# Projections of an attention layer: q and k as three f32r passes over the whole array, v as whole 128-row blocks

## Chip, cores and metric
One core of one Trainium2 chip. The metric is the time of one execution in microseconds, the median of several runs.

## The reference
Two transformer layers over x of shape (2, 1024, 128), f32. Layer 0 is causal attention with one head and a top-1 mixture of experts; layer 1 is this, and the change is in its attention part:

```python
q = shape(x @ Wq)          # B, 16 heads, 1024, 64
k = shape(x @ Wk)
v = shape(x @ Wv)
scores = jnp.einsum('bhqd,bhkd->bhqk', q, k)
...
weights = jax.nn.softmax(scores + position_bias, axis=-1)
context = jnp.einsum('bhqk,bhkd->bhqd', weights, v)
...
return context @ Wo        # then x = x + ga * this, and the feed-forward part
```

The x that goes in is the layer-normed, scaled and shifted activation, called h below. B = 2, S = 1024, H = 16 heads of DK = 64.

## The kernel before, in words
One instruction stream per engine: TensorE (PE), VectorE (DVE), ScalarE (ACT), GpSimd (POOL) and SyncE (SP, which issues DMAs). They wait for each other through named events, `ev("name")`. The order on each engine is written out by hand.

The attention of layer 1 works on pairs of heads. A unit u is one batch of one pair: 8 pairs by 2 batches, UNITS = 16. Each unit has TB = 8 tiles of 128 query rows, so there are TILES = 128 tiles. All engines go through slots n, from -2 to past 127. In slot n, `pe_slot` (L442) issues in this order:

- scores of tile n + 2 (`pe_scores`, L356): twelve f32r matmuls, three passes over high and low parts of q and k for two heads and two halves of the keys; 64 rows of the array by 128 columns;
- the first turn of tile n (`pe_turn`, L376): transposes of 64 by 64 blocks of the exponentials;
- a middle block (`middle`, L253). In most slots it is a chunk of the next unit's projections (`pe_chunk`, L323). A unit has six chunks: q and k twice each and v twice, each 512 of the 1024 rows. Units 2 to 15 have them in slots 0, 1, 2, 3, 5 and 7, unit 1 in slots 1, 2, 3, 4, 5 and 7 of the slots of the unit before. In the last unit the middle block is, in four slots, four (once one) 128 by 128 transposes of feed-forward weights (`pe_weights`, L429), and there is none in the others;
- half of the values of two tiles (`pe_values`, L394): f32 matmuls on 128 rows by 64 columns of the array, one half of the columns for each head;
- the second turn of tile n;
- in every second slot the output projection (`pe_wo`, L410).

A chunk of q or k is two f32 matmuls, one per head of the pair: 64 columns of weights each, 512 moving columns of hT (the transposed h, 128 partitions by 2048 columns). For q the columns are read backwards, because the bias strips are laid out so. A chunk of v is eight f32 matmuls, on halves of 64 rows of h. The result lies in the PSUM bank MI (unit 0: in four banks in turn). ACT copies it out (`act_chunk`), POOL makes high and low f32r parts of q and k (`pool_chunk`; in unit 0 ACT and DVE do that). Each f32 matmul appears as two records in the profile, an f32r matmul or a transpose as one.

DVE adds the bias and takes the row minimum straight from the score banks (`dve_biased`, L506), and copies the turned block out of PSUM for the second head (`dve_turned`); ACT does the exponentials (`act_exp`) and the first head's copy. POOL adds the results to x (`pool_add`). SP loads the weights of a pair (`load_weights`, into `wpair`) one pair ahead.

The loop is entered out of layer 0's experts. Their results come back by sixteen gathers. DVE scales and adds each quarter (`gathered(q)`), takes its variance (`quarter_variance`), and normalizes it (`quarter_rows`, `norm_scaled`). PE turns the quarter (`turn_rows(2, k)`, L1128), and ACT writes it into hT with scale and shift (`norm_out`, L736, an Identity). Batch 0 goes by quarters, and the chunks of unit 0 follow each quarter. Batch 1 is normalized as one (`norm_rows(2, (1,))`, L1034), and PE turns it (`turn_rows(2, 2)`, `(2, 3)`) between slots 0 and 1. The first chunk of unit 1, in slot 1, needs it.

The feed-forward part at the end has its own f32r splits (`masked`, `lowrank`, `w_parts`) and reads the same hT, written anew.

Of the kernel before, what the change touches and what calls it, by code (L numbers as in the profile page):

```python
# [22 lines left out]
P = 128  # L23
# [6 lines left out]
N = B * S  # L30
# [34 lines left out]
def build(nc, rel_hot, L0_attn_x, L0_attn_Wq, L0_attn_bq, L0_attn_Wk, L0_attn_bk, L0_attn_Wv, L0_attn_bv,  # L65
# [4 lines left out]
    with ExitStack() as ctx:  # L70
# [15 lines left out]


        x = sb("x", [P, NT, D])
        masked = sb("masked", [P, 2, 2, 512], F32R)


        with nc.sbuf_tensor("arena", [P, 8 * N], F32) as arena:
# [19 lines left out]
        qk = (qk0, qk1)  # L112
        V1 = sb("V1", [P, 2, TB, P])
        wpair = sb("wpair", [P, 2, 3, P])
        lowrank = sb("lowrank", [P, 2, 512], F32R)
        strips = sb("strips", [P, 2, 2, STRIP])
        Rsb = sb("Rsb", [P, 1, P])
        nmax = sb("nmax", [P, 2 * RING])
# [33 lines left out]
        bob = part(flat, 26 * P, D)  # L152
        gbb = part(flat, 27 * P, E)
        h_ffn = [qk0[:, 0:2, :].rearrange("p a n -> p (a n)"), qk0[:, 2:4, :].rearrange("p a n -> p (a n)")]

        passes = ((0, 0), (1, 0), (0, 1))

# [85 lines left out]
        def slots_of(u):  # L243

            return second_slots if u == 1 else chunk_slots
# [32 lines left out]
        def act_chunk(act, u, c):  # L278

            kind, q = chunk_of(u, c)  # L280
            act.wait_ge(ev("proj_full"), 2 * (6 * u + c + 1))
            if kind == "v":
                if u >= 2:
                    act.wait_ge(ev("pv_done"), 4 * (u - 1))
                act.copy(V1[:, u % 2, 4 * q:4 * q + 4, :].rearrange("p t d -> p (t d)"), chunk_bank(u, c)).then_inc(ev("high_out"), 1)
                return
            sign = -1.0 if kind == "q" else 1.0
            if u == 0:
                act.mul(qk[0][:, 0 if kind == "q" else 2, q * CK:(q + 1) * CK], chunk_bank(u, c), sign).then_inc(ev("high_out"), 1)
                return  # L290

            if 4 * u + c >= 6:
                act.wait_ge(ev("low_out"), 4 * u + c - 1)
            act.mul(raw_qk[:, c % 2, :], chunk_bank(u, c), sign).then_inc(ev("high_out"), 1)  # L294
# [28 lines left out]
        def pe_chunk(pe, u, c):  # L323

            kind, q = chunk_of(u, c)
            b, p = u % B, u // B
            if c == 0 and b == 0:
                pe.wait_ge(ev("ld_pair"), 48 * p + 48)
            if c == 0 and u == 1:
                pe.wait_ge(ev("hT_ready"), 12)  # L330
                pe.wait_ge(ev("low_out"), 4)
            bank = chunk_bank(u, c)

            if u == 0:
                if c >= 4:
                    pe.wait_ge(ev("low_out"), c - 3)
            else:
                n = (u - 1) * TB + slots_of(u)[c]
                pe.wait_ge(ev("high_out"), 6 * u + c)
                if n >= 5:  # L340
                    pe.wait_ge(ev("woB_out"), (n - 5) // 2 + 1)
            rhs = hT[:, b * S + q * CK:b * S + (q + 1) * CK]
            if kind == "q":
                rhs = bass.AP(hT, b * S + S - 1 - q * CK, [[N, P], [-1, CK]])
            for t in range(4 if kind == "v" else 1):
                for r in range(2):
                    mine = slice(r * DK, (r + 1) * DK)
                    if kind == "v":
                        at = b * S + (4 * q + t) * P + r * DK
                        ins = pe.matmul(bank[mine, t * P:(t + 1) * P], hT[:, at:at + DK], wpair[:, p % 2, 2, :], start=True, stop=True)  # L350
                    else:
                        ins = pe.matmul(bank[mine, :], wpair[:, p % 2, "qk".index(kind), mine], rhs, start=True, stop=True)  # L352
                    if t == 3 or kind != "v":
                        ins.then_inc(ev("proj_full"), 1)

        def pe_scores(pe, n):  # L356

# [193 lines left out]
        def pool_add(pool, g):  # L551
# [6 lines left out]
            pool.wait_ge(ev("woA_out"), g + 1)  # L558
            pool.tensor_tensor(x[:, t0:t0 + 2, :], x[:, t0:t0 + 2, :], wo_out[:, g % 2, 0, :, :], ALU.add).then_inc(ev("x_added"), 1)  # L559

        def pool_slot(pool, n):
            if n >= 5 and n % 2 == 1:
                pool_add(pool, (n - 5) // 2)
            what, a, c = middle(n)
            if what == "chunk":
                pool_chunk(pool, a, c)


        block = ctx.enter_context(nc.Block())
# [3 lines left out]
        def _(sp):  # L573
# [44 lines left out]
            for p in range(1, PAIRS):  # L618

                if p >= 2:  # L620
                    sp.wait_ge(ev("proj_full"), 24 * (p - 1))
                load_weights(sp, p)
                sp.wait_ge(ev("nmax_done"), 2 * B * TB * p)
                if p + 1 < PAIRS:
                    load_strips(sp, p + 1)
# [19 lines left out]
        def _(pool):  # L645
# [39 lines left out]
            for t in range(NT):  # L685
                pool.indirect_dma_start(slots_in, bass.IndirectOffsetOnAxis(ap=slot_s[:, t:t + 1], axis=0),
                                        tmp2[:, t, :], None).then_inc(ev("scattered"), 16)

            pool.wait_ge(ev("slots_stored"), 16 * E)
            for t in range(NT):  # L690
                pool.indirect_dma_start(tmp1[:, t, :], None, slots_out,
                                        bass.IndirectOffsetOnAxis(ap=slot_g[:, t:t + 1], axis=0)).then_inc(ev("gathered%d" % (t // 4)), 16)

            for n in range(-2, TILES + 4):
                pool_slot(pool, n)

# [15 lines left out]
        def _(act):  # L712
# [13 lines left out]
            def norm_out(n, batches=(0, 1), halves=(0, 1)):  # L726

                layer, m = n // 2, 2 * (n % 2)
                if n == 0:
                    act.wait_ge(ev("modc_ready"), 2)  # L730
                for k in [2 * b + half for b in batches for half in halves]:
                    act.wait_ge(ev("h_turned"), 4 * n + k + 1)
                    dst = hT[:, k * 512:(k + 1) * 512]
                    if n == 2:
                        dst = bass.AP(hT, reversed_block(k) * 512 + 511, [[N, P], [-1, 512]])
                    act.activation(dst, rows_bank(n, k), ACT.Identity,  # L736
                                   scale=modc[:, layer, m + 1, k // 2:k // 2 + 1],
                                   bias=modc[:, layer, m, k // 2:k // 2 + 1]).then_inc(ev("hT_ready"), 1)

            norm_roots(0)  # L740
            for k in range(4):
# [66 lines left out]
            for k in range(4):  # L808
                act.wait_ge(ev("low_full"), k + 1)
                if k >= 1:  # L810
                    act.wait_ge(ev("masked"), 2 * k)
                act.copy(lowrank[:, 0, :], MI[:, :]).then_inc(ev("low_ready"), 1)
                for j in range(2):
                    for c in range(FC):
                        n = k * 8 + j * FC + c
                        act.wait_ge(ev("inter_full"), n + 1)
                        if k >= 1 and j == 0 and c == 0:
                            act.wait_ge(ev("y_full"), k)
                        act.activation(act_r[:, j, c, :], four_sc[n % 4], ACT.Relu,  # L819
                                       bias=cols[:, C_BI + c:C_BI + c + 1]).then_inc(ev("relu_out"), 1)  # L820
# [3 lines left out]
        def _(dve):  # L824
# [189 lines left out]
            def quarter_rows(q):  # L1014

                dve.wait_ge(ev("root_quarter"), q + 1)
                norm_scaled(quarter(q))

            gathered(0)
            quarter_variance(0)  # L1020
            quarter_rows(0)
            gathered(1)
            quarter_variance(1)
            quarter_rows(1)
            for c in range(2):
                dve_chunk(dve, 0, c)
            gathered(2)
            for c in range(3, 5):
                dve_chunk(dve, 0, c)
            gathered(3)  # L1030
            norm_variance(2, 1)
            dve_slot(dve, -2)
            dve_slot(dve, -1)
            norm_rows(2, (1,))  # L1034
            for n in range(TILES + 4):
                dve_slot(dve, n)
                if n == TILES - 1:
                    norm_stats(3, (0,))
                    norm_rows(3, (0,))
# [32 lines left out]
            spread(0)  # L1072
            for k in range(4):
                dve.wait_ge(ev("low_ready"), k + 1)
                tt(lowrank[:, 1, :], MI[:, :], lowrank[:, 0, :].bitcast(F32), ALU.subtract).then_inc(ev("low_split"), 1)
                dve.wait_ge(ev("low_split"), k + 1)
                for j in range(2):
                    dve.wait_ge(ev("mask_full"), 2 * k + j + 1)
                    if k >= 1:
                        dve.wait_ge(ev("inter_full"), 8 * k)  # L1080
                    tt(masked[:, j, 0, :], PT[j][:, :], lowrank[:, 0, :].bitcast(F32), ALU.mult)
                    tt(masked[:, j, 1, :], PT[j][:, :], lowrank[:, 1, :].bitcast(F32), ALU.mult).then_inc(ev("masked"), 1)
                if k + 1 < 4:
                    spread(k + 1)
                if k >= 1:
# [8 lines left out]
        def _(pe):  # L1094
# [170 lines left out]
            pe.wait_ge(ev("gelu_out"), E * FC)  # L1265
            pe.wait_ge(ev("gathered0"), 16 * 4)
            turn_rows(2, 0)
            pe.wait_ge(ev("hT_ready"), 9)
            for c in range(3):
                pe_chunk(pe, 0, c)  # L1270
            turn_rows(2, 1)
            pe.wait_ge(ev("hT_ready"), 10)
            pe_chunk(pe, 0, 3)
            pe_chunk(pe, 0, 4)
            pe_slot(pe, -2)
# [5 lines left out]
            pe.wait_ge(ev("low_out"), 4)  # L1281
            turn_rows(2, 2)
            turn_rows(2, 3)
            for n in range(1, TILES + 3):
                pe_slot(pe, n)
            for b in range(B):
# [84 lines left out]
```

## Time and profile before
| | |
|---|---|
| time, median of 3 runs | 1024.79 us (1021.4 to 1026.01) |
| time of the profiled execution | 1024.79 us |
| its span, first to last instruction | 1022.8 us |
| mean granted TensorE clock | 0.958 |
| PE busy | 927.2 us (91%) |
| PE weight loads busy | 673.5 us (66%) |
| DVE busy | 667.0 us (65%) |
| ACT busy | 587.1 us (57%) |
| POOL busy | 269.7 us (26%) |

PE is an engine whose matmuls are pipelined: the ends of its records are modelled, and a block's end overlaps the start of the next. So the starts are to be compared. The weight loads (PEld) lie under the matmuls. The clock is a share of the full 2.4 GHz.

### The profile page before, as it was taken

To read this page: it belongs to the slowest core of one execution; us is meant where nothing else is said; L and a number is where in the kernel's file an instruction comes from. 1 tells how busy PE (TensorE), PEld (TensorE's weight loads), DVE (VectorE), ACT (ScalarE), POOL (GpSimd) and SP (SyncE) were. 2 spreads that over 40 slices of the span, in tenths; PEclk is the share of its full clock that TensorE was granted. 3 is DMA by queue.
4 is the path that set the end of the run, shared out by engine and by line. 5 is a ranking of instruction groups with operands and counts; after the bars stand their busy time and mean duration, and the time that the engine had idled before them with its cause. 6 is when DMAs were issued, how large, how long until landed. Compare 5 with 4: busy or idle time off the path is not lost. (4 is left out here: it accounts for less than half of the span.)

```text
span 1022.8 us, 25157 instructions
## 1 busy us (share of the span) xinstructions
PE 927.2 (91%) x10278; PEld 673.5 (66%) x10278; DVE 667.0 (65%) x1350; ACT 587.1 (57%) x976; POOL 269.7 (26%) x314
## 2 busy tenths in 40 slices
PE   7888439558999999999999999999999999997897
PEld 6466327435767677676676776767677776765686
DVE  6267501177777777777776777777777777775665
ACT  2543204237667667667766766766676676671343
POOL 1100540231242332423234142231423324113200
PEclk9999759878999999999999999999999999997999
DMA  8301231110002002000100200200020020000000
GB/s 259 114 1 47 116 95 31 52 29 1 2 1 87 2 2 87 2 2 30 60 2 2 87 2 2 87 1 3 2 87 3 1 39 2 1 3 1 1 21 21
DMA packets 27125, 35.46 MB, mean 35 GB/s; under 512 B 6042, under 2 KB 21716, under 8 KB 26836
## 3 DMA queue, kind: packets, MB, share of 16 engines
q1 hardware_dynamic: 25988, 31.76, 9.3%
q0 software_dynamic: 1024, 2.10, 0.7%
q8 instruction: 82, 1.34, 0.5%
q14 instruction: 31, 0.25, 0.1%
HBM read 28.48 MB, written 5.37 MB: 33 GB/s over the span
## 5 line engine op out<-in xcount | busy, mean ns | idle before, releaser
L515 DVE CUSTOM_DVE_ANT_0 soft<-SC,strips 128x1024 f32<-128x1024 f32 x256 | 303.3, 1222 | 17.9 <-PE SC L371 17.9
L481 ACT ACTIVATE soft<-soft,nmax 128x1024 f32<-128x1024 f32 x256 | 293.9, 1149 | 3.2 <-DVE nmax L515 3.2
L523 DVE COPY PTs<-PT 128x1024 f32<-128x1024 f32 x128 | 156.7, 1225 | 176.3 <-PE PT L389 176.3
L405 PE MATMUL CX<-PTs,V 128*64 128x256 f32 x2048 | 246.5, 383 | 5.7 <-DVE wo_out L532 4.3
L473 ACT COPY PTs<-PT 128x1024 f32<-128x1024 f32 x128 | 129.7, 1013 | 212.3 <-PE PT L389 212.3
L371 PE MATMUL SC<-qk 64*128 64x512 f32 x1536 | 211.7, 408 | 7.3 <-DVE nmax L515 6.5
L389 PEld LDWEIGHTS PT<-ident,soft 64*128 64x128 f32 x4096 | 155.9, 139 | 86.0 <-issue 71.5
L405 PEld LDWEIGHTS CX<-PTs,V 128*64 128x64 f32 x2048 | 143.8, 138 | 98.2 <-issue 36.8
L389 PE MATMUL PT<-ident,soft 64*128 64x64 f32 x4096 | 180.0, 227 | 3.8 <-DVE PTs L523 2.4
L371 PEld LDWEIGHTS SC<-qk 64*128 64x128 f32 x1536 | 137.1, 188 | 32.2 <-issue 4.9
L556 POOL TENSOR_TENSOR x<-x,wo_out 128x256 f32<-128x256 f32 x64 | 47.3, 739 | 263.2 <-DVE wo_out L532 263.2
L318 POOL CAST qk<-raw_qk 128x512 fp32r<-128x512 f32 x60 | 36.8, 613 | 243.7 <-ACT raw_qk L294 243.7
L320 POOL TENSOR_TENSOR qk<-raw_qk,qk 128x512 fp32r<-128x512 f32 x60 | 77.5, 1292 | 4.8
L352 PE MATMUL MI<-hT,wpair 128*64 128x512 f32 x244 | 65.8, 618 | 0.9 <-ACT hT L736 0.9
L784 ACT ACTIVATE probsT<-SC,cols 128x384 f32<-128x384 f32 x32 | 18.6, 580 | 53.8 <-PE SC L1251 52.2
L481 ACT ACTIVATION_READ_ACCUMULATOR soft<-soft,nmax 128x1 f32 x256 | 49.2, 192 | 0.0
L559 POOL TENSOR_TENSOR x<-x,wo_out 128x256 f32<-128x256 f32 x64 | 47.1, 735 | 5.0
L424 PE MATMUL CX<-wog,ctxs 64*128 64x128 f32 x256 | 42.9, 288 | 0.5 <-ACT ctxs L504 0.5
L424 PE MATMUL MI<-wog,ctxs 64*128 64x128 f32 x256 | 42.9, 288 | 0.0
L1101 PE MATMUL SC<-ident 128*128 128x128 f32 x110 | 17.0, 310 | 24.8 <-DMA slots_in<-probsT,arena 24.8
L819 ACT ACTIVATE probsT<-SC,cols 128x512 f32<-128x512 f32 x32 | 21.8, 690 | 28.1 <-PE SC L1333 28.0
L424 PEld LDWEIGHTS CX<-wog,ctxs 64*128 64x128 f32 x256 | 34.3, 192 | 1.7 <-ACT ctxs L504 1.3
(226 smaller groups left out, 977.9 us busy)
## 6 DMA issues: line engine op xcount, KB each, us to landing
strips<-bias_vec SPq DMA_DIRECT2D x8, 1920.0 KB, 7.0
arena<-in_L_ffn_w SPq DMA_DIRECT2D x1, 2048.0 KB, 10.1
slots_in<-arena SPq DMA_DIRECT2D x1, 1536.0 KB, 9.1
arena<-slots_in SPq DMA_DIRECT2D x8, 192.0 KB, 3.7
slots_out<-arena SPq DMA_DIRECT2D x8, 192.0 KB, 2.0
x<-in_L_attn_x SPq DMA_DIRECT2D x2, 512.0 KB, 4.8
out<-x SPq DMA_DIRECT2D x4, 256.0 KB, 2.3
arena<-in_L_wmod SPq DMA_DIRECT2D x2, 384.0 KB, 5.5
```

The costliest lines, as they stand in the source:

```text
L320: pool.tensor_tensor(qk[u % 2][:, k + 1, at], raw_qk[:, c % 2, :], qk[u % 2][:, k, at].bitcast(F32), ALU.subtract).then_inc(ev("low_out"), 1)
L352: ins = pe.matmul(bank[mine, :], wpair[:, p % 2, "qk".index(kind), mine], rhs, start=True, stop=True)
L371: ins = pe.matmul(SC[hd][:, k * CK:(k + 1) * CK], qk[u % 2][mine, qp, i * P:(i + 1) * P], qk[u % 2][mine, kp, k * CK:(k + 1) * CK], start= ...
L389: ins = pe.transpose(PT[r][:, t * DK:(t + 1) * DK], soft[mine, n % RING, hd, t * P:(t + 1) * P], ident[mine, mine])
L405: ins = pe.matmul(CX[hd * DK:(hd + 1) * DK, 0:2 * P], V1[:, vb, t, hd * DK:(hd + 1) * DK], PTs[:, g % 2, hd, t, :], start=(t == 0), stop=( ...
L424: ins = pe.matmul(dst, ctxs[mine, g % 4, t * P:(t + 1) * P], wog[mine, u % B, u // B, :], start=(hd == 1 or (g == GROUPS - 1 and t == 0)), ...
L473: act.copy(turned_out(n, 0), turned_in(0)).then_inc(ev("ptA_out"), 1)
L481: act.activation(soft[:, n % RING, hd, :], soft[:, n % RING, hd, :], ACT.Exp, bias=nmax[:, j:j + 1], scale=-1.0, accum_out=rsum[:, hd, n % ...
L515: dve.tensor_tensor_reduce(soft[:, n % RING, hd, :], SC[hd][:, :], strips[:, u // B % 2, hd, i * P:i * P + S], 1.0, 3.4e38, ALU.add, ALU.m ...
L523: dve.tensor_copy(turned_out(n, 1), turned_in(1)).then_inc(ev("ptB_out"), 1)
L556: pool.tensor_tensor(x[:, t0:t0 + 2, :], x[:, t0:t0 + 2, :], wo_out[:, g % 2, 1, :, :], ALU.add).then_inc(ev("x_half"), 1)
L559: pool.tensor_tensor(x[:, t0:t0 + 2, :], x[:, t0:t0 + 2, :], wo_out[:, g % 2, 0, :, :], ALU.add).then_inc(ev("x_added"), 1)
```

## The change
q and k chunks become three f32r matmuls over all 128 columns of weights (both heads at once): high h with high weights, low h with high weights, high h with low weights. v chunks become four f32 matmuls on 128 rows of h each. For this:

- h is split into `h_high` and `h_low` when it is written: ACT makes the high part behind each of the four Identities; DVE the low part of blocks 0 and 1, POOL of blocks 2 and 3;
- POOL splits the q and k weights of each pair into `wsplit` (`pool_split`): pair 0 before the gathers, the others in slot 4 of the pair before;
- PE waits for `h_split` 1 and 2 ahead of the chunks of unit 0, for `h_split` 4 ahead of slot 1, and for `w_split` in the first chunk of each pair;
- DVE normalizes batch 1 before `dve_slot(-1)` instead of after it;
- `masked` and `lowrank` of the feed-forward part now lie in the memory of `h_low` and `h_high`;
- `proj_full` counts once per chunk instead of twice.

```diff
-            for t in range(4 if kind == "v" else 1):
-                for r in range(2):
-                    mine = slice(r * DK, (r + 1) * DK)
-                    if kind == "v":
-                        at = b * S + (4 * q + t) * P + r * DK
-                        ins = pe.matmul(bank[mine, t * P:(t + 1) * P], hT[:, at:at + DK], wpair[:, p % 2, 2, :], start=True, stop=True)
-                    else:
-                        ins = pe.matmul(bank[mine, :], wpair[:, p % 2, "qk".index(kind), mine], rhs, start=True, stop=True)
-                    if t == 3 or kind != "v":
-                        ins.then_inc(ev("proj_full"), 1)
+            if kind == "v":
+                for t in range(4):
+                    ins = pe.matmul(bank[:, t * P:(t + 1) * P], hT[:, b * S + (4 * q + t) * P:b * S + (4 * q + t + 1) * P], wpair[:, p % 2, 2, :], start=True, stop=True)
+            else:
+
+                for n, (hp, wp) in enumerate(((0, 0), (1, 0), (0, 1))):
+                    rhs = h_parts[hp][:, b * S + q * CK:b * S + (q + 1) * CK]
+                    if kind == "q":
+                        rhs = bass.AP(h_parts[hp], b * S + S - 1 - q * CK, [[N, P], [-1, CK]])
+                    ins = pe.matmul(bank, wsplit[:, p % 2, wp, "qk".index(kind), :], rhs, start=(n == 0), stop=(n == 2))
+            ins.then_inc(ev("proj_full"), 1)
...
+        def pool_split(pool, p):
+
+            pool.wait_ge(ev("ld_pair"), 48 * p + 48)
+            pool.tensor_copy(wsplit[:, p % 2, 0, :, :], wpair[:, p % 2, 0:2, :]).then_inc(ev("w_high"), 1)
+            pool.wait_ge(ev("w_high"), p + 1)
+            pool.tensor_tensor(wsplit[:, p % 2, 1, :, :], wpair[:, p % 2, 0:2, :], wsplit[:, p % 2, 0, :, :].bitcast(F32),
+                               ALU.subtract).then_inc(ev("w_split"), 1)
...
+            if n % (B * TB) == 4 and n // (B * TB) + 1 < PAIRS:
+                pool_split(pool, n // (B * TB) + 1)
...
+            for k in range(2, 4):
+                pool.wait_ge(ev("h_high"), k + 1)
+                at = slice(reversed_block(k) * 512, (reversed_block(k) + 1) * 512)
+                pool.tensor_tensor(h_low[:, at], hT[:, at], h_high[:, at].bitcast(F32), ALU.subtract).then_inc(ev("h_split"), 1)
             for n in range(-2, TILES + 4):
                 pool_slot(pool, n)
...
+                    if n == 2:
+
+                        act.wait_ge(ev("hT_ready"), 4 * n + k + 1)
+                        at = slice(reversed_block(k) * 512, (reversed_block(k) + 1) * 512)
+                        act.copy(h_high[:, at], hT[:, at]).then_inc(ev("h_high"), 1)
...
+            def split_h(k):
+
+                at = slice(reversed_block(k) * 512, (reversed_block(k) + 1) * 512)
+                dve.wait_ge(ev("h_high"), k + 1)
+                tt(h_low[:, at], hT[:, at], h_high[:, at].bitcast(F32), ALU.subtract).then_inc(ev("h_split"), 1)
+
             gathered(0)
             quarter_variance(0)
             quarter_rows(0)
             gathered(1)
             quarter_variance(1)
+            split_h(0)
             quarter_rows(1)
             for c in range(2):
                 dve_chunk(dve, 0, c)
             gathered(2)
+            split_h(1)
             for c in range(3, 5):
                 dve_chunk(dve, 0, c)
             gathered(3)
             norm_variance(2, 1)
             dve_slot(dve, -2)
-            dve_slot(dve, -1)
             norm_rows(2, (1,))
-            for n in range(TILES + 4):
+            for n in range(-1, TILES + 4):
                 dve_slot(dve, n)
...
             turn_rows(2, 0)
-            pe.wait_ge(ev("hT_ready"), 9)
+            pe.wait_ge(ev("h_split"), 1)
             for c in range(3):
                 pe_chunk(pe, 0, c)
             turn_rows(2, 1)
-            pe.wait_ge(ev("hT_ready"), 10)
+            pe.wait_ge(ev("h_split"), 2)
             pe_chunk(pe, 0, 3)
...
             turn_rows(2, 2)
             turn_rows(2, 3)
+            pe.wait_ge(ev("h_split"), 4)
             for n in range(1, TILES + 3):
                 pe_slot(pe, n)
```

## Rows read from the trace of the kernel before

**Rows 1.** The page's slices of the span: busy tenths of PE, and its granted clock

```profile
PE   7888439558999999999999999999999999997897
PEclk9999759878999999999999999999999999997999
```

**Rows 2.** Stage table, the loop: window, length, then busy us of PE, PEld, DVE, ACT, POOL; clock

```profile
250.00:912.00 662.00, 662.00 (x8528) 467.18 (x8528) 482.71 (x791) 459.90 (x763) 200.37 (x238) 1.00 0.07 23
```

**Rows 3.** Timeline of PE in four slots: start us, duration us, line, operation, output<-inputs

```profile
709.00 1.09 PE L350 MATMUL MI<-wpair,hT 128*64 128x128 f32 x16
709.92 1.90 PE L405 MATMUL CX<-PTs,V 128*64 128x256 f32 x16
711.75 0.71 PE L389 MATMUL PT<-ident,soft 64*128 64x64 f32 x16
...
714.55 1.08 PE L352 MATMUL MI<-hT,wpair 128*64 128x512 f32 x4
715.46 1.90 PE L405 MATMUL CX<-PTs,V 128*64 128x256 f32 x16
717.28 0.72 PE L389 MATMUL PT<-ident,soft 64*128 64x64 f32 x16
...
888.58 0.66 PE L439 MATMUL MI<-ident,strips 128*128 128x128 f32 x4
...
891.04 0.71 PE L389 MATMUL PT<-ident,soft 64*128 64x64 f32 x16
...
899.33 1.95 PE L405 MATMUL CX<-PTs,V 128*64 128x256 f32 x16
901.20 0.71 PE L389 MATMUL PT<-ident,soft 64*128 64x64 f32 x16
```

**Rows 4.** Timeline of PE in the feed-forward stage, where its blocks use the full array

```profile
965.63 5.72 PE L1333 MATMUL SC<-masked,w_parts 128*128 128x512 f32 x24 [1.16 <-DVE masked L1082]
971.18 1.02 PE L1310 MATMUL MI<-hT,strips 128*128 128x512 f32 x2
972.04 1.04 PE L1318 MATMUL PT<-ident,strips 128*128 128x128 f32 x8
972.91 3.78 PE L1343 MATMUL CX<-strips,probsT 128*128 128x128 f32 x32
976.45 3.00 PE L1299 MATMUL SC<-qk,w_parts 128*128 128x512 f32 x12
```

**Rows 5.** Groups by line and form: busy us, mean ns of one (two weight loads, one of POOL)

```profile
L1333 PEld LDWEIGHTS SC<-masked,w_parts 128*128 128x128 f32 x96 | 18.0, 188 | 5.2 <-DVE masked L1082 1.4
L1343 PEld LDWEIGHTS CX<-strips,probsT 128*128 128x128 f32 x128 | 14.6, 192 | 2.0 <-DVE probsT L1089 1.9
L439 PEld LDWEIGHTS MI<-ident,strips 128*128 128x128 f32 x12 | 1.3, 141 | 0.2
L320 POOL TENSOR_TENSOR qk<-raw_qk,qk 128x512 fp32r<-128x512 f32 x60 | 77.5, 1292 | 4.8
```

**Rows 6.** Timeline of the entrance to the loop, 208 to 246 us; idle time and its releaser in brackets

```profile
210.93 3.68 PE L352 MATMUL PT<-hT,wpair 128*64 128x512 f32 x8 [0.87 <-ACT hT L736]
...
211.95 0.17 DVE L1011 TENSOR_SCALAR st<-mv 128x4 f32<-128x4 f32 x1
...
214.39 1.92 PE L350 MATMUL CX<-wpair,hT 128*64 128x128 f32 x16
...
227.50 2.93 PE L371 MATMUL SC<-qk 64*128 64x512 f32 x12 [4.08 <-DVE nmax L515]
...
230.44 1.22 DVE L515 CUSTOM_DVE_ANT_0 soft<-SC,strips 128x1024 f32<-128x1024 f32 x1 [3.08 <-PE SC L371]
...
232.73 0.20 DVE L862 RECIPROCAL st<-st 128x8 f32<-128x8 f32 x1
...
235.87 1.22 DVE L515 CUSTOM_DVE_ANT_0 soft<-SC,strips 128x1024 f32<-128x1024 f32 x1
...
239.79 2.16 PE L371 MATMUL SC<-qk 64*128 64x512 f32 x12
```

More of the change, by code:

```diff
@@ L88, in build @@
         x = sb("x", [P, NT, D])
-        masked = sb("masked", [P, 2, 2, 512], F32R)
+        h_high = sb("h_high", [P, N], F32R)
+        h_low = sb("h_low", [P, N], F32R)
+        h_parts = (h_high, h_low)
         with nc.sbuf_tensor("arena", [P, 8 * N], F32) as arena:
@@ L114, in build @@
         wpair = sb("wpair", [P, 2, 3, P])
-        lowrank = sb("lowrank", [P, 2, 512], F32R)
+        wsplit = sb("wsplit", [P, 2, 2, 2, P], F32R)
         strips = sb("strips", [P, 2, 2, STRIP])
@@ L154, in build @@
         h_ffn = [qk0[:, 0:2, :].rearrange("p a n -> p (a n)"), qk0[:, 2:4, :].rearrange("p a n -> p (a n)")]
+        lowrank = [part(h_high, 0, 512), part(h_high, 512, 512)]
+        masked = h_low[:, :].rearrange("p (j a n) -> p j a n", j=2, a=2)
         passes = ((0, 0), (1, 0), (0, 1))
@@ L280, in act_chunk @@
             kind, q = chunk_of(u, c)
-            act.wait_ge(ev("proj_full"), 2 * (6 * u + c + 1))
+            act.wait_ge(ev("proj_full"), 6 * u + c + 1)
             if kind == "v":
@@ L327, in pe_chunk @@
             if c == 0 and b == 0:
[L328 to L331, printed above, removed]
+                pe.wait_ge(ev("w_split"), p + 1)
             bank = chunk_bank(u, c)
@@ L338, in pe_chunk @@
                 n = (u - 1) * TB + slots_of(u)[c]
+                if u == 1 and c == 0:
+                    pe.wait_ge(ev("low_out"), 4)
                 pe.wait_ge(ev("high_out"), 6 * u + c)
@@ L341, in pe_chunk @@
                     pe.wait_ge(ev("woB_out"), (n - 5) // 2 + 1)
-            rhs = hT[:, b * S + q * CK:b * S + (q + 1) * CK]
-            if kind == "q":
-                rhs = bass.AP(hT, b * S + S - 1 - q * CK, [[N, P], [-1, CK]])
-            for t in range(4 if kind == "v" else 1):
-                for r in range(2):
-                    mine = slice(r * DK, (r + 1) * DK)
-                    if kind == "v":
-                        at = b * S + (4 * q + t) * P + r * DK
-                        ins = pe.matmul(bank[mine, t * P:(t + 1) * P], hT[:, at:at + DK], wpair[:, p % 2, 2, :], start=True, stop=True)
-                    else:
-                        ins = pe.matmul(bank[mine, :], wpair[:, p % 2, "qk".index(kind), mine], rhs, start=True, stop=True)
-                    if t == 3 or kind != "v":
-                        ins.then_inc(ev("proj_full"), 1)
+            if kind == "v":
[8 more added lines that the diff above has]
+            ins.then_inc(ev("proj_full"), 1)
         def pe_scores(pe, n):
@@ L620, in _ @@
                 if p >= 2:
-                    sp.wait_ge(ev("proj_full"), 24 * (p - 1))
+                    sp.wait_ge(ev("proj_full"), 12 * (p - 1))
                 load_weights(sp, p)
@@ L687, in _ @@
                                         tmp2[:, t, :], None).then_inc(ev("scattered"), 16)
+            pool_split(pool, 0)
             pool.wait_ge(ev("slots_stored"), 16 * E)
@@ L811, in _ @@
                     act.wait_ge(ev("masked"), 2 * k)
-                act.copy(lowrank[:, 0, :], MI[:, :]).then_inc(ev("low_ready"), 1)
+                act.copy(lowrank[0], MI[:, :]).then_inc(ev("low_ready"), 1)
                 for j in range(2):
@@ L1074, in _ @@
                 dve.wait_ge(ev("low_ready"), k + 1)
-                tt(lowrank[:, 1, :], MI[:, :], lowrank[:, 0, :].bitcast(F32), ALU.subtract).then_inc(ev("low_split"), 1)
+                tt(lowrank[1], MI[:, :], lowrank[0].bitcast(F32), ALU.subtract).then_inc(ev("low_split"), 1)
                 dve.wait_ge(ev("low_split"), k + 1)
@@ L1080, in _ @@
                         dve.wait_ge(ev("inter_full"), 8 * k)
-                    tt(masked[:, j, 0, :], PT[j][:, :], lowrank[:, 0, :].bitcast(F32), ALU.mult)
-                    tt(masked[:, j, 1, :], PT[j][:, :], lowrank[:, 1, :].bitcast(F32), ALU.mult).then_inc(ev("masked"), 1)
+                    tt(masked[:, j, 0, :], PT[j][:, :], lowrank[0].bitcast(F32), ALU.mult)
+                    tt(masked[:, j, 1, :], PT[j][:, :], lowrank[1].bitcast(F32), ALU.mult).then_inc(ev("masked"), 1)
                 if k + 1 < 4:
```

## The prediction
> **What bounds the kernel now.** Start with the slices of the page [rows 1]: PE is at nine tenths or more in nearly all, and its granted clock is at its full level from the eleventh slice to near the end. The stage from 250 to 912 us [rows 2] shows the same in numbers: PE is busy in 662.00 of 662.00 us at a clock of 1.00, while DVE, ACT and POOL are busy in 483, 460 and 200. So in the attention loop one only has to count PE's own work, and whatever PE spends more or less moves the end one for one.
>
> The timeline of PE [rows 3] splits a slot. A block's cost is the distance from its start to the next block's start, since the ends overlap. In a slot without a chunk the values start at 899.33 and the second turn at 901.20: 1.87 us. With a k chunk of L352 it is 714.55, 715.46, 717.28: chunk and values together 2.73, so the chunk adds 0.86. With a v chunk of L350 it is 709.00, 709.92, 711.75: 2.75, so it adds 0.88. Of the 60 q and k chunks and 30 v chunks of units 1 to 15, all but the first show these numbers within 0.02 us.
>
> The other place where the change works is the entrance to the loop, 208 to 246 us [rows 6]. There PE waits for DVE and ACT in gaps of 4.08 and 0.87 us, and the same scores take 2.93 us behind a gap and 1.64 in the loop.
>
> **The loop: what a chunk costs after.** A q or k chunk becomes three f32r matmuls with 128 weights columns and 512 moving columns. The trace has that very shape in the last stage [rows 4]: 24 of L1333 take 971.18 - 965.63 = 5.55 us, 0.231 each, weights changed each time; three are 0.69. A v chunk becomes four f32 matmuls 128x128 by 128, two records each: 32 records of L1343 take 976.45 - 972.91 = 3.54, 0.111 each; eight are 0.89, where the halves now need 0.92.
>
> By that alone q and k would gain. But both chunks now stand between a turn block (64 by 64) and values (128 by 64), which share their array shape with the old chunks and not with the new ones. The last unit shows what a full-array block in this place does: L439, four f32 transposes, sits exactly there [rows 3]. From its start at 888.58 to the second turn at 891.04 are 2.46 us. Eight transposes of the same shape back to back, L1318, take 972.91 - 972.04 = 0.87 [rows 4], so four are 0.435. What is left is 2.025 against 1.87 without a block: changing to the full array and back costs 0.155 us in each slot. (The Trainium skill, TensorEngine Tiling (Array Packing), section Key Properties, says that changing the tiling mode, not only the tile, drains the engine. The trace agrees: 0.155 us. By the rule a chunk in a third mode pays this each time; without it the loop would come out as in the second rival.)
>
> So, from chunk start to second turn: q or k 0.69 + 2.025 = 2.72 instead of 2.73, -0.01 x 60 = -0.6 us; v 0.89 + 2.025 = 2.91 instead of 2.75, +0.16 x 30 = +4.8. **Loop: +4.2 us.** The bounds: the price of the change of shape could be nil and the hand-over as good as from chunk to values now (1.83 rather than 1.87); then q and k give 0.69 + 1.83 = 2.52, -0.21 x 60, and v 0.89 + 1.83 = 2.72, -0.03 x 30, together -13.5. Or the first weight load is in the open: a f32r or f32 one takes 188 to 192 ns, one of a transpose 141 [rows 5], so 0.05 more in each of 90 chunks, +8.7 in all. I take the middle value, since L439 stands in the very place. (The Trainium skill, TensorE: Matmul & The Clock Gate, section on a matmul of 512 columns, measures 215.7 ns start to start, without weights changed; with that an estimate for the loop would be 2.8 us lower.)
>
> The q chunk reads its moving operand backwards. It does so now too, but at f32, where 512 columns take 0.43 us per record (L1310 [rows 4]); no row shows f32r backwards. Lower bound: as forwards, 0. Upper: half rate, 0.69 more in 30 chunks, +21. I take 0, since q and k chunks cost the same today.
>
> pool_split adds two operations per pair to POOL, 256 columns wide. L320 does 512 columns in 1.29 us [rows 5], so both are about 1 us, in slot 4 of a pair, twelve slots before slot 16 and four before the chunk that uses them at slot 8. Behind them in POOL's queue stands pool_add, whose result DVE's dve_wo of two groups later waits for. POOL is busy 200 of 662 us. Nothing. The weights of the pair were loaded some six slots before; if a load were late, PE would stop at slot 8. The first pool_split lies in the stage in which POOL waits for the experts' rows anyway. SP's one wait only counts the same events by halves.
>
> **The entrance, step by step** [rows 6].
> (a) Chunk 0 starts at 210.93 as soon as hT's block is written. Now ACT also copies 512 columns (0.58 us, as its copy of L285 does) and DVE subtracts as many (0.69, as its addition of L1001). But DVE has first to finish quarter_variance(1), 212.12; the copy is done by then. So PE starts at about 212.95: +2.0. quarter_rows(1), behind it on DVE, starts 0.5 later, which still is before PE needs it.
> (b) Three chunks at the low clock: two took 214.39 - 210.93 = 3.46, now 6 x 0.46 = 2.77; v 1.86, now 8 x 0.222 = 1.78. -0.8, so turn_rows(2, 1) is at +1.2.
> (c) Behind its Identity again copy and subtraction, with two hand-overs 1.4: chunk 3 at +2.6; the chunk itself gives 0.2 back: scores(0), which wait for its low part, at +2.4.
> (d) DVE does gathered(3), the variance and the biased scores of tile 0 in one stretch after chunk 4's low part (from 220.77 to 227.4), and scores(1) wait for them: still +2.4.
> (e) norm_rows(2, 1) now stands before the biased scores of tile 1. It takes 235.87 - 232.73 = 3.1 us and falls into the 3.08 us in which DVE waits for scores(1): +0.1, scores(2) at 235.5. In exchange the biased scores of tile 2 no longer wait for it, and begin at 237.5, +1.6.
> (f) ACT's copy of turn(0, 0) now comes at 238.3 to 239.3, and its exps of tile 2 behind it end at 241.6; before, the Identities followed them at 239.42. Then Identity, copy, Identity, copy, 0.66, 0.6, 0.66, 0.6. POOL subtracts block 2 from 243.1 and block 3 from 244.5, 1.28 each, to 245.8. PE's new wait for four splits stands ahead of slot 1, so it holds scores(3), turn(1, 0), the chunk, turn(1, 1) and, through them, DVE and ACT. Before, scores(3) ran at 239.79, under the Identities. **+6.0 us.** The chunk itself is no earlier for this: turn(1, 1) waits for ACT's copy. Bounds: +4, if DVE and ACT run closer than I sum; +9, if PE's 3.5 us of idleness lower the clock for the next blocks as after the 4.08 us gap at 227.50, where scores took 2.93 us rather than 1.64.
>
> masked and lowrank at the end only change place; same operations and no new waits. The tail stays.
>
> **Sum.** The profiled execution took 1024.79 us, which is also the median of the runs shown; its span is 1022.8. 1024.79 + 4.2 + 6.0 = 1035.0.
>
> **The rivals.**
> 1. Forecast, both steps: 1035. 64%.
> 2. The array changes shape for free, or the f32r matmuls overlap it: loop -13.5, entrance +6.0: 1017.3. For it: the work per q or k chunk falls from 0.86 to 0.69. Against: L439's three blocks, all dearer than their work by about 0.15. It ends faster; the balance is even where the price is 0.09 us a chunk instead of 0.155. 11%.
> 3. The entrance is hidden, because ACT and DVE catch up what PE lost in the first slots, +1 rather than +6, or the loop price lies near 0.1: 1027 to 1030. Against: PE has no gaps afterwards in which it could catch up. 17%.
> 4. f32r backwards is slow: 1056. For it only that no row shows it. 5%. The remaining 3% is a wait I don't see, on either side.
>
> A measurement of this kernel tells about 0.5% (5 us) from no change. Slower by more than that: rival 1, rival 4 and a little of 3, 73%. Within: most of 3 and the weak side of 2, 17%. Faster: 10%. The range for 8 in 10 runs from 1022 to 1045: the forecast with both steps' bounds (+4 and +9 at the entrance, up to +8.7 in the loop), rival 3, and the nearer part of rival 2.
>
> **What would show it.** Start to start in the loop: q and k chunk 0.85 and the values behind 1.87; v chunk 1.04. If instead they are 0.69 and 0.89, rival 2 holds; q near 1.5 with k at 0.85 is rival 4. At the entrance: chunk 0 near 213.0, scores(3) near 245.8, with PE idle for some 3.5 us before them. The q and k numbers matter most: 0.1 us there is 6 us of time, and it would make the prediction wrong by itself.

## The result

The changed kernel takes 1039.67 us, the median of 6 runs (1037.82 to 1042.87), against 1023.62 us (1021.4 to 1026.01) before. The ratio is 1.0163, with a 95% interval of 1.0140 to 1.0186: slower by 16 us. Its profiled execution took 1039.06 us, with a span of 1037.3.

The timeline of PE in the changed kernel, one v slot, one slot without a chunk and one k slot, answers to [rows 3]:

```profile
712.32 1.16 PE L347 MATMUL MI<-wpair,hT 128*128 128x128 f32 x8
713.41 1.95 PE L406 MATMUL CX<-PTs,V 128*64 128x256 f32 x16
715.29 0.71 PE L390 MATMUL PT<-ident,soft 64*128 64x64 f32 x16
...
718.09 1.95 PE L406 MATMUL CX<-PTs,V 128*64 128x256 f32 x16
719.97 0.71 PE L390 MATMUL PT<-ident,soft 64*128 64x64 f32 x16
...
254.71 0.50 PE L354 MATMUL MI<-h_high,wsplit 128*128 128x512 f32 x1
255.04 0.40 PE L354 MATMUL MI<-h_low,wsplit 128*128 128x512 f32 x1
255.28 0.40 PE L354 MATMUL MI<-h_high,wsplit 128*128 128x512 f32 x1
255.60 1.95 PE L406 MATMUL CX<-PTs,V 128*64 128x256 f32 x16
257.48 0.71 PE L390 MATMUL PT<-ident,soft 64*128 64x64 f32 x16
```

A q slot, whose moving columns are read backwards, starts its chunk and its values here:

```profile
260.28 0.50 PE L354 MATMUL MI<-h_high,wsplit 128*128 128x512 f32 x1
...
261.18 1.95 PE L406 MATMUL CX<-PTs,V 128*64 128x256 f32 x16
```

A v chunk now takes 1.09 us to the start of the values, and these take 1.88: 2.97 instead of 2.75. A k chunk takes 0.89, a q chunk 0.90, and the values 1.88: 2.77 to 2.78 instead of 2.73. The slot without a chunk is as before, and its values take 1.88 too; behind the old chunks they took 1.83 (709.92 to 711.75 [rows 3]). The loop's stage, which answers to [rows 2], still has PE busy all the time at full clock; so these differences go into the time whole:

```profile
258.00:918.00 660.00, 660.00 (x8096) 472.91 (x8092) 474.73 (x778) 452.75 (x751) 206.67 (x250) 1.00 0.07 23
```

The entrance answers to [rows 6]. PE in the changed kernel:

```profile
212.98 0.80 PE L354 MATMUL PT<-h_high,wsplit 128*128 128x512 f32 x1 [2.84 <-DVE h_low L1045]
...
220.72 0.80 PE L354 MATMUL MI<-h_high,wsplit 128*128 128x512 f32 x1 [2.92 <-DVE h_low L1045]
...
223.78 1.66 PE L372 MATMUL SC<-qk 64*128 64x512 f32 x12
...
231.04 2.93 PE L372 MATMUL SC<-qk 64*128 64x512 f32 x12 [4.52 <-DVE nmax L516]
236.41 2.09 PE L372 MATMUL SC<-qk 64*128 64x512 f32 x12 [2.44 <-DVE nmax L516]
...
246.93 2.93 PE L372 MATMUL SC<-qk 64*128 64x512 f32 x12 [3.33 <-POOL h_low L710]
...
252.43 1.65 PE L372 MATMUL SC<-qk 64*128 64x512 f32 x12
```

Scores(3) start at 246.93 instead of 239.79, and scores(4), the first of the next slot, at 252.43 instead of 244.51.

Single profiles of one version differ by some microseconds before and after the attention, where hardly anything is changed. So the table cuts each profile into four stages by starts on PE: up to the turn of quarter 0 (208.97 before), from there to scores(4) (the entrance), from there to the last scores (the loop), and the rest.

| kernel | to the turn | entrance | loop | rest |
|---|---|---|---|---|
| before | 208.97 | 35.54 | 667.83 | 110.46 |
| changed | 209.05 | 43.38 | 676.34 | 108.53 |
| changed, again | 212.13 | 44.01 | 676.16 | 110.50 |
| v in halves | 211.81 | 44.02 | 669.77 | 110.40 |
| late wait | 211.98 | 39.41 | 676.34 | 112.47 |
| late wait, again | 210.58 | 41.01 | 676.52 | 110.09 |
| v in halves, late wait | 207.60 | 39.31 | 670.10 | 108.59 |
| old matmuls | 206.62 | 43.57 | 667.67 | 112.54 |
| rows first | 206.68 | 34.41 | 667.69 | 108.42 |

The loop's length agrees to 0.4 us in all kernels that have the same loop code; the first and last columns scatter by 5.5 and 4.1 us. Entrance and loop of the changed kernel are 7.8 to 8.5 and 8.3 to 8.5 us above the one profile of before, 16 to 17 together, as the times say. The entrance of before is less certain than its loop: the four kernels with added blocks below are the kernel before up to there, and less their one added block their entrances are 34.0 to 34.9 us, not 35.5. So the entrance may have cost up to 1.5 us more than the table says.

### The profile page after: what moved, and what is told of

Same layout as the page of the kernel before. It is cut to its first block and busy times, and to the rows that moved or that the text cites. A ratio compares the mean times of both kernels' runs of the same rounds, so it can differ in the third digit from the quotient of the medians.

```text
span 1037.3 us, 24542 instructions
## 1 busy us (share of the span) xinstructions
PE 934.1 (90%) x9958; PEld 687.5 (66%) x9958; DVE 668.4 (64%) x1352; ACT 590.0 (57%) x980; POOL 281.7 (27%) x332
## 5 line engine op out<-in xcount | busy, mean ns | idle before, releaser
L406 PE MATMUL CX<-PTs,V 128*64 128x256 f32 x2048 | 250.7, 387 | 5.7 <-DVE wo_out L533 4.3
L406 PEld LDWEIGHTS CX<-PTs,V 128*64 128x64 f32 x2048 | 136.7, 137 | 89.7 <-issue 24.6
L372 PEld LDWEIGHTS SC<-qk 64*128 64x128 f32 x1536 | 137.1, 188 | 35.5 <-issue 4.7
L354 PE MATMUL MI<-h_high,wsplit 128*128 128x512 f32 x122 | 55.6, 455 | 2.9 <-DVE h_low L1045 2.9
L298 ACT ACTIVATE raw_qk<-MI 128x512 f32<-128x512 f32 x60 | 35.2, 587 | 0.0
```

Source lines behind the costliest of these rows:

```text
L354: ins = pe.matmul(bank, wsplit[:, p % 2, wp, "qk".index(kind), :], rhs, start=(n == 0), stop=(n == 2))
L372: ins = pe.matmul(SC[hd][:, k * CK:(k + 1) * CK], qk[u % 2][mine, qp, i * P:(i + 1) * P], qk[u % 2][mine, kp, k * CK:(k + 1) * CK], start= ...
L406: ins = pe.matmul(CX[hd * DK:(hd + 1) * DK, 0:2 * P], V1[:, vb, t, hd * DK:(hd + 1) * DK], PTs[:, g % 2, hd, t, :], start=(t == 0), stop=( ...
```

## The experiments

**What a block in another array shape costs.** The array shape of a block is the part of the 128 by 128 array that each of its matmuls takes, rows by columns, and its row shows it ahead of the sizes: `128*64` for the values and the old chunks, `128*128` for the new ones. The turns are at `64*128`, 64 by 128 and not 64 by 64 as was said ahead; each has 64 rows of weights and 128 columns. Four kernels are the kernel before with full-array work put ahead of each of the 90 chunks of units 1 to 15, into the bank that the chunk overwrites:

```diff
+            if u > 0:
+                for _ in range(1):      # range(5) in the second kernel
+                    pe.transpose(bank[:, 0:P], ident[:, :], ident[:, :])
...
+                for _ in range(1):      # range(3) in the fourth kernel; two records each
+                    pe.matmul(bank[:, 0:P], ident[:, :], ident[:, :], start=True, stop=True)
```

One transpose: 

> The kernel before with one full-array transpose (128 by 128 of the identity) ahead of each chunk of units 1 to 15, into the bank that the chunk then overwrites. The intercept at no work is what going to the full array and back costs. Theory: 0.11 of work and 0.155 for the change of shape, so 0.26 us more per chunk, 24 us in all for 90 chunks. Rival, changing the shape is free: 0.11 per chunk, 10 us.

Five: 

> The kernel before with five such transposes ahead of each chunk. Theory: 5 x 0.109 + 0.155 = 0.70 us per chunk, 63 us in all; against one transpose the difference is four times 0.109 and the price is the same. Rival, each transpose costs more here than back to back: the difference to one is clearly over 0.44.

One f32 matmul: 

> The kernel before with one full-array f32 matmul (128 by 128 by 128, two records) ahead of each chunk. Theory, the part of the price by which the changed kernel's chunks exceed L439's (0.20 against 0.155) is the first weight load, 188 to 192 ns rather than 141, which nothing hides after a change of shape: 0.22 of work and 0.20, so 0.42 us per chunk. Rival, the first weight load plays no part: 0.22 + 0.155 = 0.38.

Three: 

> The kernel before with three such f32 matmuls ahead of each chunk. Theory: 6 x 0.111 + 0.20 = 0.87 us per chunk. Rival: 0.67 + 0.155 = 0.82. With one matmul it gives slope and intercept.

The timelines of PE, in this order, each from the start of the added block to the start of the chunk:

```profile
701.13 0.33 PE L344 MATMUL MI<-ident 128*128 128x128 f32 x1
701.39 1.08 PE L355 MATMUL MI<-hT,wpair 128*64 128x512 f32 x4
```

```profile
705.78 0.76 PE L344 MATMUL MI<-ident 128*128 128x128 f32 x5
706.47 1.09 PE L353 MATMUL MI<-wpair,hT 128*64 128x128 f32 x16
```

```profile
704.80 0.49 PE L344 MATMUL MI<-ident 128*128 128x128 f32 x2
705.22 1.08 PE L355 MATMUL MI<-hT,wpair 128*64 128x512 f32 x4
```

```profile
707.58 0.94 PE L344 MATMUL MI<-ident 128*128 128x128 f32 x6
708.45 1.09 PE L353 MATMUL MI<-wpair,hT 128*64 128x128 f32 x16
```

0.26 and 0.69 us for one and five transposes: 0.108 each, and 0.152 that does not depend on their number. 0.42 and 0.87 for two and six records of f32 matmuls: 0.112 each, and 0.195. The kernels took 1046.23, 1086.3, 1060.74 and 1106.96 us beside 1024.5 (one timed run each), 22, 62, 36 and 82 us more; 90 times the block is 23, 62, 38 and 78. The loops of their profiles are 23.1, 61.8, 36.9 and 76.9 us longer than that of before. Work at the back-to-back rate plus a price per block, 0.15 or 0.20 by kind, is what was expected; no price at all is refuted. The difference of 0.043 us is near that of the weight loads, 188 to 192 ns against 141 [rows 5], which fits a first load that nothing hides; no record shows this by itself, and it stays an argument. (The Trainium skill, TensorEngine Tiling (Array Packing), Key Properties, says that a change of tiling mode drains the engine. The intercepts agree.)

It could also be that every block put between turn and values pays such a price, whatever its shape. The old chunks say no. In the kernel before, two of them follow each other at full clock at the entrance, 0.90 us apart:

```profile
218.13 1.08 PE L352 MATMUL MI<-hT,wpair 128*64 128x512 f32 x4 [0.87 <-ACT hT L736]
219.03 1.03 PE L352 MATMUL PT<-hT,wpair 128*64 128x512 f32 x4
```

One of them between turn and values adds 0.86 us to its slot [rows 3], so no price on top of its work.

**Six passes instead of three.** The changed kernel with `(0, 0), (1, 0), (0, 1)` gone through twice in each q and k chunk, which doubles q and k:

> The changed kernel with each of the three f32r passes of a q or k chunk issued twice (the result of q and k is doubled). Theory, a price once per chunk of about 0.20 us and 0.231 per pass: the chunk takes 0.89 + 0.69 = 1.58 us start to start, and the kernel about 42 us more than the changed one. Rival, each pass in this place costs 0.89 / 3 = 0.297: 1.78 us, and 53 us more.

```profile
714.81 0.50 PE L354 MATMUL MI<-h_high,wsplit 128*128 128x512 f32 x1
715.14 0.40 PE L354 MATMUL MI<-h_low,wsplit 128*128 128x512 f32 x1
715.38 0.63 PE L354 MATMUL MI<-h_high,wsplit 128*128 128x512 f32 x2
715.85 0.40 PE L354 MATMUL MI<-h_low,wsplit 128*128 128x512 f32 x1
716.08 0.40 PE L354 MATMUL MI<-h_high,wsplit 128*128 128x512 f32 x1
716.41 1.95 PE L406 MATMUL CX<-PTs,V 128*64 128x256 f32 x16
```

This q chunk takes 1.60 us, against 0.90 in the changed kernel: three passes more are 0.70, 0.233 each, and 0.20 stays. So 0.90 is three passes at nearly the rate of L1333 [rows 4] and a price once per chunk. The time was 1084.77 us (one run), 45 above the changed kernel, where 42 were expected and 53 by the rival; the profile has 41.3 of it in the loop and 4.1 in the entrance, whose chunks are doubled too. The PE lines also show where the price sits: the first pass is 0.33 from the second, the last 0.33 from the values, those between 0.23 to 0.24. A v chunk of the changed kernel looks the same, record by record: its second record starts 0.21 us behind the first, the others 0.11 apart, and the values 0.20 behind the last. About half the price lies at each change of shape, and dearer weight loads within the chunk are no part of it.

**v in halves.** The changed kernel with the eight 64-column matmuls of v back:

```diff
                 for t in range(4):
-                    ins = pe.matmul(bank[:, t * P:(t + 1) * P], hT[:, b * S + (4 * q + t) * P:b * S + (4 * q + t + 1) * P], wpair[:, p % 2, 2, :], start=True, stop=True)
+                    for r in range(2):
+                        at = b * S + (4 * q + t) * P + r * DK
+                        ins = pe.matmul(bank[r * DK:(r + 1) * DK, t * P:(t + 1) * P], hT[:, at:at + DK], wpair[:, p % 2, 2, :], start=True, stop=True)
```

> The changed kernel with the v chunks as before (eight f32 matmuls of 64 columns of weights). Theory, a block in another array shape than the values costs some 0.2 us above its work: v chunk and values fall from 2.97 to 2.75 us, 30 times, so 6.5 us less than the changed kernel, some 1.009 to 1.010 of the time before. Rival, the v chunk costs more because of its full-width weight loads and would so in any place: the same gain, but then the q and k chunks, whose 0.89 us is 0.20 above three passes at 0.231, would have no reason for their excess, and I would expect them to become cheaper or dearer where their neighbours change. Here they should stay at 0.89 to 0.90.

Measured 1033.29 us, ratio 1.0094 (1.0055 to 1.0132). The loop falls from 676.34 to 669.77, by 6.6 us, and the v slot's rows are those of before:

```profile
721.76 1.09 PE L349 MATMUL MI<-wpair,hT 128*64 128x128 f32 x16
722.68 1.90 PE L408 MATMUL CX<-PTs,V 128*64 128x256 f32 x16
724.51 0.71 PE L392 MATMUL PT<-ident,soft 64*128 64x64 f32 x16
```

q and k stay at 0.89 to 0.90. So of the loop's 8.5 us, 6.6 are v's and 1.9 q's and k's.

**The entrance alone.** The changed kernel with all matmuls of the chunks as before, and all splits and new waits kept:

```diff
-                for n, (hp, wp) in enumerate(((0, 0), (1, 0), (0, 1))):
...
+                rhs = hT[:, b * S + q * CK:b * S + (q + 1) * CK]
...
+                for r in range(2):
+                    mine = slice(r * DK, (r + 1) * DK)
+                    ins = pe.matmul(bank[mine, :], wpair[:, p % 2, "qk".index(kind), mine], rhs, start=True, stop=True)
```

> The changed kernel with all matmuls of the chunks as before, but all splits of h and weights and all new waits kept: the entrance alone. Theory, the loop's share is 8.3 us (q and k 1.9, v 6.4): the kernel takes 6 to 8 us more than before, a ratio of 1.006 to 1.008, and the loop shows 0.91 and 1.83 again. Rival, PE or the other engines in the loop suffer from POOL's splits or the new memory layout: more than 9 us above before.

Measured 1034.07 us, ratio 1.0112 (1.0070 to 1.0155). This is 11.7 us above the kernel before beside it, more than the 6 to 8 expected and, taken alone, what the rival said, though the interval reaches down into the expectation. The profile refutes the rival: the loop is at 667.67, as before, and the entrance at 43.57, 8.0 us above before. So POOL's splits and the memory layout cost the loop nothing. The profile accounts for 8.0 of the 11.7 us; what the rest is, no profile shows.

**The late wait.** PE's wait for the four splits of h, moved from ahead of slot 1 to the chunk that reads them:

```diff
                 if u == 1 and c == 0:
                     pe.wait_ge(ev("low_out"), 4)
+                    pe.wait_ge(ev("h_split"), 4)
...
             turn_rows(2, 3)
-            pe.wait_ge(ev("h_split"), 4)
```

> The changed kernel with PE's wait for four splits of h moved from ahead of slot 1 to the first chunk of unit 1. Theory, this wait holds scores(3) and turn(1, 0), which need no split: scores(3) run under ACT's Identities from about 243.5, the gap of 3.33 us at 246.93 shrinks to about 1 us or shifts to the chunk, and the clock stays up; slot 2 starts 2 to 4 us earlier. Rival, the splits on ACT and POOL are the path and PE only waits in another place: less than 1 us back.

Again, beside the changed kernel again:

> The changed kernel with the late wait once more, to see whether the 4.0 us that its first profile shows between the turn of quarter 0 and the scores of tile 4 also show in the time. Theory, they do: 0.003 to 0.005 lower than the changed kernel beside it. Rival, they are given back behind the loop by a lower clock there, since the end of the loop only shifts: the same time as the changed kernel.

> The changed kernel once more, beside the next three on one chip, since the executions of every version spread over some 8 us and the single profiles differ in the stages before and after the attention. Expected: 1.014 to 1.019 again; loop and entrance as in its first profile, 8.3 and 7.9 us above before.

The first time 1041.29 us (ratio 1.0162, 1.0117 to 1.0206), the second 1038.66 (1.0140, 1.0109 to 1.0172); the changed kernel beside it 1039.90 (1.0148, 1.0117 to 1.0180). PE in the second profile:

```profile
244.61 1.65 PE L373 MATMUL SC<-qk 64*128 64x512 f32 x12
246.10 0.65 PE L391 MATMUL PT<-ident,soft 64*128 64x64 f32 x16
249.17 0.77 PE L355 MATMUL MI<-h_high,wsplit 128*128 128x512 f32 x1 [2.41 <-issue]
...
251.59 1.98 PE L373 MATMUL SC<-qk 64*128 64x512 f32 x12
```

Scores(3) follow the turns at once and take 1.65 us instead of 2.93; what is left of the wait stands ahead of the chunk. The entrances are 39.41 and 41.01 instead of 43.38 and 44.01, 2.4 to 4.6 us less. The two differ by the clock in slot 1: in the first profile the wait ahead of the chunk left PE idle for 1.06 us and the granted clock stayed at 1.00, in the second for 2.41 us, and the clock was 0.50 behind it. The times do not confirm the gain on their own: 1.2 us less side by side, inside the intervals. The rest column of the first run was longest of the changed versions with this loop, 112.47, but that of the second was not; that the gain is given back behind the loop is not shown.

**Both edits together.**

> Both cures on the changed kernel: v chunks in halves and the late wait; q and k remain f32r. Theory, 6.5 and some 4 us come back, and q and k cost 1.9 us more than before: ratio 1.004 to 1.008. Rival, the f32r passes pay after all once the other costs are gone: 1.000 or lower.

Measured 1028.09 us, ratio 1.0054 (1.0031 to 1.0076), from 12 runs. The two edits take back 11 of 16 us. v in halves alone had 1.0094, which leaves some 4 us to the late wait; the intervals of the two overlap, but the entrances, 39.31 against 44.02, say the same. The kernel stays above before: its loop is 2.3 us longer, so the f32r passes of q and k do not pay even then, and its entrance 3.8.

**Rows first.** The kernel before with the one edit `norm_rows(2, (1,))` ahead of `dve_slot(dve, -1)`:

> The kernel before with the one edit of the change that costs nothing: DVE normalizes batch 1 ahead of slot -1, in the time in which it waits for scores(1). Theory: the biased scores of tile 2 start 1 us earlier, but PE, which turns tile 0 and batch 1 meanwhile, does not need them sooner; 0 to 1 us gained, a ratio of 0.999 to 1.000. Rival, it delays the biased scores of tile 1 and costs 1 to 3 us.

Measured 1023.76 us against 1023.01, ratio 1.0006 (0.9981 to 1.0031), no change. Its loop is 667.69; its entrance of 34.41 is 1.1 less than the one profile of before, but within the 34.0 to 35.5 that the kernel before shows there. No version here beats the kernel before.

## Why the prediction was right in direction and low in size

It said 1035.0, slower, in 1022 to 1045; the time is 1039.67. The change is +16.0 where +10.2 was forecast: loop +4.2 was +8.5, entrance +6.0 was +7.9, each close to the upper bound that the prediction gave it (+8.7, +9). That the time itself is only 4.7 us off is in part luck: the sum started from 1024.79, 1.2 above the median of before.

- **PE alone sets the loop**: right. Every 0.01 us per chunk shows in the length of the stage.
- **Work per chunk**: right. Three passes at 0.231 and eight records at 0.111 were measured again as slopes of 0.233 and 0.112.
- **The price of the other shape, 0.155 us**: right for transposes (0.152), too low for these chunks (0.195). This is the term that was mis-sized. (Of the neighbours only the values share their shape with the old chunks; the turns do not. So before there was one change of shape between turn and values, and now there are two.) L439 stands in the same place, but with the cheaper weight load; the prediction named that 0.05 as its upper bound and chose the middle value. 0.04 x 90 is 3.6 of the loop's 4.3 us missed; the values' 1.88, taken as 1.87, are nearly all of the rest. The upper bound gave +8.7, and +8.5 came.
- **q read backwards at f32r**: taken at nothing, right to 0.01 us: q chunks take 0.900 on the mean, k chunks 0.891.
- **POOL's weight splits**: nothing, right.
- **(a) chunk 0 at +2.0**: right, 212.98 against a forecast of 212.95. (b) was +0.95 against +1.2; the v chunk took 1.50 us, not 1.78, as the clock had begun to rise in it (0.58).
- **(c)** Chunk 3 at +2.6, measured 220.72 - 218.13 = +2.59. But scores(0) were forecast at +2.4 and came at +3.05, since the two chunks were given their full-clock length. Behind 2.92 us of idleness they ran at the low clock; the stage table has 0.50 there:

```profile
220.70:223.70 3.00, 2.93 (x6) 1.82 (x6) 0.67 (x1) 0.61 (x2) 0.00 (x0) 0.50 0.00 0
```

  and 1.00 before, in the same place, behind a gap of 0.87 us:

```profile
218.10:220.00 1.90, 1.87 (x8) 0.49 (x8) 0.64 (x5) 0.60 (x1) 0.00 (x0) 1.00 0.00 0
```

  But the length of the gap alone does not decide it. The old-matmuls kernel waits longer still in this place, and its chunks run at the full clock:

```profile
218.83 1.08 PE L357 MATMUL MI<-hT,wpair 128*64 128x512 f32 x4 [3.37 <-DVE h_low L1048]
```

```profile
218.83:221.33 2.50, 1.94 (x9) 0.49 (x10) 0.69 (x1) 1.11 (x2) 0.00 (x0) 1.00 0.00 0
```

  So the low clock behind the new wait was a risk that the forecast left out, and not a certainty.

- **(d)** +2.4 was +3.54: the two chunks now come 1.28 us apart, and DVE, which takes 0.69 for each, waits 0.59 between them, as the row shows:

```profile
223.03 0.69 DVE L307 SCALAR_TENSOR_TENSOR qk<-MI,qk 128x512 fp32r<-128x512 f32 x1 [2.37 <-ACT qk L293]
224.31 0.69 DVE L307 SCALAR_TENSOR_TENSOR qk<-PT,qk 128x512 fp32r<-128x512 f32 x1 [0.59 <-ACT qk L293]
```

- **(e)** DVE's rows fit into its wait: right, scores(2) keep the distance, +3.54.
- **(f)** From scores(2) to scores(3) 3.4 more were forecast and 3.6 came; the chain ACT, ACT, POOL is as it was written out. Then slot 1 began at the low clock and took 5.50 us instead of 4.72, the other 0.8. This was named as a bound (+9) and not taken.

The rivals: free change of shape is refuted by the four kernels with added blocks. The price at which the balance is even was given as 0.09 us; by the forecast's own terms, -0.17 x 60 + 0.01 x 30 + 6.0 without the price, it is 0.04, and 0.09 holds only with the hand-over of 1.83. f32r backwards is refuted by the q slots. The hidden entrance is refuted by the old-matmuls kernel, which keeps 8.0 us in it.

## What to carry to other kernels

On a saturated PE, cost a new block as its work plus a price for changing the array's shape, and count these changes before you count columns: here 0.86 us of f32 in the neighbours' shape and 0.69 us of f32r in another come out within 0.04 us of each other, with the f32r the dearer. Take that price from a block of the same kind, as transposes were 0.04 us cheaper than matmuls here, or measure it with one and with several dummy matmuls. In a stage where PE waits for others, ask of each longer gap what the next blocks would cost at the lower clock, and whether the wait stands ahead of only the work that needs it.

## What the runs showed of the hardware

- Going from a 64 by 128 shape over a full-array block to 128 by 64, instead of directly: 0.152 us over the work for f32 transposes, 0.195 for f32 matmuls, 0.20 for f32r passes, about half of it at each change.
- f32r with 512 moving columns read backwards: 0.233 us per pass, as forwards.
- Scores of one and the same shape: 2.93 us at 1.2 GHz behind idle stretches of 3.33 and 4.52 us, 1.65 at 2.4 GHz.
- The granted clock was 0.50 behind idle stretches of PE of 2.41 and 2.92 us, and 1.00 behind one of 3.37 us.
